# The D times u term of a state-space stage: products with diagonal tiles, or a scaled copy that is transposed

## What was changed

For batches 1 to 3 ScalarE writes u scaled by half of D (one value for each partition) into `st[0]`, four activations of 128 x 512, between two of its pieces in the shared step. The `init` pieces then transpose tiles of `st[0]` instead of multiplying tiles of u with the diagonal tiles. Each transpose waits for the semaphore `ud_ready`.

```diff
+        ud_ready = sem("ud_ready")
...
                     elif kind == "init":
                         for et in range(T):
-                            mm = pe.matmul(ps[:, et * P:(et + 1) * P], u[:, et, i * P:(i + 1) * P], diag_D[:, et, :],
-                                           start=True, stop=True)
+                            pe.wait_ge(ud_ready, T * (m - 1) + et + 1)
+                            mm = pe.transpose(ps[:, et * P:(et + 1) * P], st[0][:, et, i * P:(i + 1) * P], ident[:])
...
+            def scale_u(m):
+
+                for et in range(T):
+                    act.wait_ge(u_ready, T * m + et + 1)
+                    act.activation(st[0][:, et, :], u[:, et, :], ACT.Copy, scale=half_D[:, et:et + 1]).then_inc(ud_ready, 1)
...
             def shared_step(b, m=None):
 
                 def between(j):
+                    if j == 2 and m is not None:
+                        scale_u(m)
                     if j == 3 and m is not None:
                         front_dt(m, 0)
                         front_init(m, 1)
```

## The program it belongs to

```python
u = silu(conv(in_proj_w @ ctx) + conv_b)                      # (batch, 512 channels, 512 positions)
x_dbl = x_proj_w @ u                                          # dt_lo, Bm, Cm
delta = softplus(dt_proj_w @ dt_lo + dt_proj_b)
state = state * exp(delta_t * A) + (delta_t * u_t) * B_t      # scan over 512 positions, 16 states
y_t = sum_n state * C_t
y = (y + D[None, :, None] * u) * silu(z)                      # z = layernorm(x)
x = x + tanh(g_xattn) * swapaxes(y, 1, 2)
x = x + tanh(g_ffn) * (shared_ffn(layernorm(x)) + sum over 7 experts of ffn_e(layernorm(x)) * w_e)
```

## Where the time went without the edit

| | |
|---|---|
| median of 3 runs | 1459.77 us (1454.85 to 1462.46) |
| the profiled execution | 1457.98 us, its span 1456.2 us |
| PE busy | 1387.4 us (95%) |
| PEld busy | 1070.6 us (74%) |
| DVE busy | 1052.0 us (72%) |
| ACT busy | 510.9 us (35%) |
| POOL busy | 431.0 us (30%) |
| granted TensorE clock, mean | 0.981 |
| chain that ended last | PE 72%; DVE 18%; issue 5%; ACT 5% |

### Profiler output for the unedited kernel

The page is one execution under the profiler, slowest core; times in us unless marked ns, Lnnn a source line. Parts: engine busy times, 40 slices in busy tenths (PEclk is TensorE's granted clock), DMA queues, the critical chain, the costliest instruction groups (busy, mean ns, idle before and its releaser), DMA issues.

```text
span 1456.2 us, 18121 instructions
## 1 busy us (share of the span) xinstructions
PE 1387.4 (95%) x6290; PEld 1070.6 (74%) x6290; DVE 1052.0 (72%) x1271; ACT 510.9 (35%) x859; POOL 431.0 (30%) x224
## 2 busy tenths in 40 slices
PE   8787889999999999999999999999999999999999
PEld 4444466777777787787777886877777888888887
DVE  6788877888998976689989875788999853222222
ACT  4767636544343323532323123532323111111111
POOL 0000023687776831122323211132323212111111
PEclk8899999999999999999999999999999999999999
DMA  6234424757765666455555465565555555555552
GB/s 212 79 131 138 159 72 147 259 217 263 242 235 209 237 210 212 149 188 178 183 171 179 158 245 171 174 195 175 180 180 180 191 194 186 196 190 194 178 173 86
DMA packets 90797, 266.38 MB, mean 183 GB/s; under 512 B 11472, under 2 KB 11600, under 8 KB 90336
## 3 DMA queue, kind: packets, MB, share of 16 engines
q1 hardware_dynamic: 85472, 258.39, 52.3%
q10 hardware_dynamic: 5248, 6.96, 1.4%
HBM read 207.39 MB, written 57.93 MB: 182 GB/s over the span
## 4 chain that ended last, share of the span: by engine, by line
PE 72%; DVE 18%; issue 5%; ACT 5%; DMA 0%; ACTq 0%; DVEq 0%; POOL 0%
PE ps_hg L466 19%; PE ps_h L466 17%; PE ps_y L466 13%; PE ps_y L625 8%; DVE st L1163 7%; PE ps_mid L544 5%; DVE y_rows L1169 3%; PE ps_h L536 3%; ACT dA L817 2%; DVE st L1154 1%; DVE u L1043 1%; PE ps_mid L514 1%; DVE h_tmp L1288 1%; DVE h_tmp L1293 1%; PE ps_mid L510 1%
## 5 line engine op out<-in xcount | busy, mean ns | idle before, releaser
L1444 POOL TENSOR_TENSOR h_lo<-h_tmp,h_hi 128x512 fp32r<-128x512 f32 x128 | 281.3, 2198 | 749.4 <-ACT h_hi L894 707.9
L466 PE MATMUL ps_hg<-x_hi,wg_split 128*128 128x512 f32 x1024 | 349.3, 402 | 0.3 <-DVE h_tmp L1293 0.3
L466 PE MATMUL ps_h<-x_hi,w_split 128*128 128x512 f32 x1024 | 347.0, 400 | 2.1 <-DVE x_lo L1220 1.8
L1163 DVE TENSOR_TENSOR_SCAN st<-dA,st 128x1024 f32<-128x1024 f32 x128 | 296.4, 2325 | 0.0
L466 PE MATMUL ps_y<-w_split,h_hi 128*128 128x512 f32 x1024 | 256.9, 398 | 1.2 <-ACT h_hi L894 1.2
L894 ACT ACTIVATE h_hi<-h_tmp 128x512 fp32r<-128x512 f32 x128 | 80.9, 632 | 436.0 <-DVE h_tmp L1293 436.0
L466 PEld LDWEIGHTS ps_hg<-x_hi,wg_split 128*128 128x128 f32 x1024 | 195.3, 191 | 41.4 <-DVE h_tmp L1293 0.7
L466 PEld LDWEIGHTS ps_h<-x_hi,w_split 128*128 128x128 f32 x1024 | 192.9, 188 | 42.5 <-DVE x_lo L1220 2.1
L466 PEld LDWEIGHTS ps_y<-w_split,h_hi 128*128 128x128 f32 x1024 | 188.8, 189 | 39.9 <-ACT h_hi L894 2.4
L1288 DVE SCALAR_TENSOR_TENSOR h_tmp<-h_tmp,ps_h 128x512 f32<-128x512 f32 x128 | 87.8, 686 | 162.5 <-ACT h_tmp L888 162.0
L466 PE MATMUL ps_hg<-x_lo,wg_split 128*128 128x512 f32 x512 | 201.7, 394 | 0.0
(11 more groups left out here) (144 smaller groups left out, 1109.5 us busy)
## 6 DMA issues: line engine op xcount, KB each, us to landing
w_split<-split_scratch SPq DMA_DIRECT2D x192, 512.0 KB, 5.0
wg_split<-split_scratch SPq DMA_DIRECT2D x96, 512.0 KB, 4.3
split_scratch<-w_split SPq DMA_DIRECT2D x64, 512.0 KB, 4.2
b_all<-xd_scratch SPq DMA_DIRECT2D x64, 256.0 KB, 3.9
split_scratch<-wg_split SPq DMA_DIRECT2D x32, 512.0 KB, 3.0
w_raw<-in_W_dram SPq DMA_DIRECT2D x14, 1024.0 KB, 7.5
wg_raw<-in_Wg_dram SPq DMA_DIRECT2D x7, 1024.0 KB, 9.8
dA<-in_x_dram SPq DMA_DIRECT2D x4, 1024.0 KB, 8.5
```

The costliest lines, as they stand in the source:

```text
L466: mm = pe.matmul(out_, lhs[a], rhs[c], start=first and q == 0, stop=last and q == len(sides) - 1)
L1163: dve.tensor_tensor_scan(flat[1], flat[0], flat[1], 0.0, ALU.mult, ALU.add).then_inc(scan_done, 1)
L1444: pool.tensor_tensor(h_lo[:, j, :], h_tmp[j % 2][:], h_hi[:, j, :].bitcast(F32), ALU.subtract).then_inc(hl_ready, 1)
```

## Measured

Change in run time: -0.32%.

The changed kernel takes 1453.88 us (median of 20 runs, 1448.48 to 1456.44), the kernel before 1458.34 us (20 runs, 1453.53 to 1462.46). The ratio is 0.9968, 95% interval 0.9958 to 0.9978: 4.7 us faster (3.2 to 6.1). The profiled execution took 1455.52 us, its span is 1453.7 us.

A forecast was written before the change was run, and what follows sets the result against it. The prediction took TensorE's gapless matmuls to bound the shared steps: 7.8 us at most from twelve shorter pieces, less 1.8 us for waits, ScalarE's copies free, so about 6 us faster, 1453.8 us, within 1447 to 1461.

The forecast's parts named there:

- TensorE bounds the shared step, so a shorter piece reaches the end: Shared steps: TensorE's matmuls run without a gap, so 0.65 us less for each of 12 pieces saves 7.8 us at most.
- A piece falls to 0.44 us, as z pieces do, plus 0.15 us for its four waits: Init pieces: 1.09 us falls to 0.44 us; the transposes' own waits add an estimated 0.15 us each, 1.8 us in all.
- Batch 1's gain passes through although VectorE leads behind it: Behind batch 0's shared step TensorE waits 14.9 us for VectorE-led scans; most of the gain should still pass through.
- ScalarE's copies are free: Shared steps: four copies of 0.6 us, 2.4 us a batch, fit ScalarE's 2.91 us wait before h_hi and cost nothing.
- Nothing else changes: Not stated in the prediction, whose sum has no term for the granted clock.

## Review

### Why the prediction was right, and where its steps missed

The main cause: four 128 x 128 transposes take half as many matmul passes as four fp32 products of that size, and TensorE is the engine that every shared step waits for. The piece of D times u fell from 1.09 to 0.59 us, twelve times, 6.0 us on the chain that ends last. The kernel got 4.7 us faster (3.2 to 6.1; ratio 0.9968), from 1458.34 to 1453.88 us. 1453.8 us had been forecast, within 1447 to 1461, and a change of less than half a per cent had been called likeliest. That the two times meet within 0.1 us is luck: the forecast took 6.0 us off 1459.77 us, the median of three runs, and over twenty runs the kernel before takes 1458.34 us; the gain was 4.7 us.

- *TensorE bounds the shared step, so a shorter piece reaches the end.* Right. In the shared steps of batches 2 and 3 the chain stays matmuls without a gap. With each piece's transposes made twice (1.02 us again) more than half of the gain was gone: 2.0 us faster than before (0.3 to 3.9), and some 0.6 us when the clock's part is taken off (below); the pieces are 12 x 0.07 = 0.8 us shorter.
- *A piece falls to 0.44 us, as z pieces do, plus 0.15 us for its four waits.* The sum was met, 0.59 us, but by luck, and this step failed: the waits cost nothing. With one wait for a piece in place of four it still took 0.59 us. The z piece was the wrong yardstick: it stands behind fp32r products and its weight loads follow theirs at once, while this piece stands behind fp32 matmuls of 512 columns and its first load comes 0.76 us after their last. The products had the same entry. That the neighbour makes it is read from such rows; no run changed the neighbour. Taken from the runs, a transpose adds 0.11 us (1.02 - 0.59 over four) and a pass of a product too (1.09 - 0.64 over four); a product of 128 x 128 in fp32 shows as two such passes, a transpose as one. So the saving is four passes, 4 x 0.11 = 0.45 us, and 0.50 us as the chain shows it.
- *Batch 1's gain passes through although VectorE leads behind it.* Right: with the change made for batch 1 alone the kernel was 4.5 us faster (2.6 to 6.4), and some 2.2 us faster when the clock's part is taken off (below). One piece of its four gave little, for TensorE then waited 0.4 us for ScalarE's copy of xdbl (this row is of the changed kernel):

```profile
229.42 1.09 PE L515 MATMUL ps_mid<-xdbl,dt_w 16*128 16x512 f32 x2 [0.41 <-ACT xdbl L788]
```

- *ScalarE's copies are free.* Right: with the copies alone added the kernel took 1458.54 us, ratio 0.9997 (0.9986 to 1.0008). They took 2.55 us in an idle stretch of 2.91 us (2.4 us had been forecast), which left 0.47 us.
- *Nothing else changes.* This unsaid step failed: the granted clock was left out of the sum. With short pieces the clock fell to 0.5 (1.2 GHz) for 3.4 us behind the small matmuls of the dt and ccols pieces, and sixteen products took 5.44 us in place of 3.86 us. In the shared steps that carry the fronts of batches 2 and 3 this was so in 8 of 8 steps with short pieces and in 1 of 8 with long ones. Against that the second routed step of batch 0 kept its clock in 4 of 4 traces with a short piece in batch 1 (42.4 us, once 42.5) and lost it in 4 of 4 with a long one (44.0 us).
- These falls go with the length and place of the pieces, not with transposes in the place of products. Two of four products alone (0.64 us a piece) lost the clock in both shared steps; transposes made twice (1.02 us) kept it in both. The Trainium skill says in "TensorE: Matmul & The Clock Gate", Part 4 (PE-mode transpose), that a transpose does not count as busy for the clock in the way other matmuls do. These two runs show no such effect: with pieces of nearly equal length (1.02 and 1.09 us) the steps with transposes held the full clock.

The account by the traces: pieces 1.5 us in batch 1 (three of four) and 2.0 us in each of batches 2 and 3, 5.5 us; the routed step's clock gives 1.6 us; the shared step of batch 3's front loses 1.6 us, and that of batch 2's front 1.6 us in three cases of four (1 of 4 lost it already). 5.5 + 1.6 - 1.6 - 1.2 = 4.3 us, against 4.7 us measured (3.2 to 6.1). So the clock, which the forecast left out, took back some 1.2 us.

One trace for each kernel is a thin base for that, but the mean granted clock of every run gives the same picture. With the full-clock time that a run lacks, span times (1 - clock), taken off its span, the changed kernel is 6.4 to 6.7 us faster than the kernel before (1422.0 against 1428.4 and 1428.7 us), and it lacks 0.8 to 1.8 us more of it (29.5 against 28.7 and 27.7 us). This is an estimate; the standard errors are 0.2 to 0.4 us. By times alone the change in batch 1 (4.5 us) and that in batches 2 and 3 (3.2 us, 1.5 to 5.0) make 7.7 us, 3 us above the whole change. With the clock taken off they are worth 2.2 and 3.9 us, 6.1 us together, so the pieces' savings add up. Batch 1 alone came out so fast because it lacks 2.4 us less (26.3 against 28.7 us), and batches 2 and 3 alone lack 0.8 us more.

What stays open: how the length of the pieces reaches the clock. It fell once in batch 2's front with long pieces, and behind ccols in batch 1's front it did not follow the pieces' length (2 of 4 either way). There it followed what the clock had done before: where it fell, it had been at 0.5 for 6.8 to 10.2 us around the start of the step, and for 3.4 us where it didn't. So the clock's own past may be a second cause; no run held it fixed. Nor was one made that kept the clock up with short pieces in batches 2 and 3; that a stretch at 0.5 costs its 1.6 us is read from the chain, and from the changed kernel's own runs: nine with a mean clock of 0.979 have a mean span of 1452.9 us, three with 0.983 one of 1447.3 us.

### What to carry to other kernels

In fp32 a product with a diagonal or identity tile costs two passes for each 128 x 128 tile and a transpose one (0.11 us each here, with about 0.15 us of entry where the piece stood behind fp32 matmuls of 512 columns), so a column scaling that another engine can make in its idle time turns the product into a transpose and frees TensorE. Price a small piece from pieces that stand behind the same kind of neighbour. And where TensorE leads, look at the granted clock row by row around the small matmuls before a gain is counted: pieces shorter by half a microsecond went with a loss of 1.6 us behind them. Where every run lists its mean clock, compare that as well; here it told the pieces' gain from the clock's.

### What the runs showed of the hardware that I had not expected

- The granted clock can fall while TensorE has no idle time at all. In the changed kernel it fell behind a chain of 2.75 us of full products, a 1.05 us dt piece and a 0.99 us ccols piece, all busy, and stayed at 0.5 for 3.4 us.
- The same chain ahead of it (2.75, 1.05, 0.99 us) kept the clock in other traces; in batch 3's step it fell in 4 of 4 traces where the two earlier pieces were 0.45 to 0.50 us shorter, and in 0 of 4 where they were not.
- Semaphore waits that are long met cost nothing measurable on TensorE: with four of them or with one, the piece took 0.59 us.
